# The first attention's mask: from identity products on TensorE to ScalarE copies into the score banks

### What does this kernel compute?

```python
h_q = (x @ w_q.T).reshape(b, lq, H, DH)            # 32 heads of 128
h_k = (key_value_states @ w_k.T).reshape(b, lk, H, DH)
h_v = (key_value_states @ w_v.T).reshape(b, lk, H, DH)
score = jnp.einsum('bqhd,bkhd->bhqk', h_q, h_k)
score = score + position_bias[None]
score = jnp.where(m, score, -jnp.inf)              # m: the mask, one per sequence
score = jax.nn.softmax(score, axis=-1)
score = jnp.where(m, score, 0.0)
attn = jnp.einsum('bhqk,bkhd->bqhd', score, h_v).reshape(b, lq, H * DH)
out = attn @ w_out.T
...
normalized = flat / absmax                         # NF4: blocks of 64 weights
idx = jnp.searchsorted(bounds, normalized)
dequantized = NF4_CODE[idx] * absmax
```

### What was edited?

ScalarE copies the mask into each score bank after VectorE has read the bank's last scores, and the score products add to what lies there. The copies for a head stand between ScalarE's other work while the head before is under way; only the two banks of the very first head are still filled by identity products, ahead of the loop. A new semaphore, s_masked, takes the place of s_biased in TensorE's wait.

```diff
--- before.py
+++ after.py
@@ -474,6 +474,7 @@
     s_ev = sem("s_ev")
     s_oadd = sem("s_oadd")
     s_score = sem("s_score")
+    s_masked = sem("s_masked")
     s_biased = sem("s_biased")
     s_max = sem("s_max")
     s_exp = sem("s_exp")
@@ -668,6 +669,7 @@
         @block.scalar
         def _(act):
             act.sem_inc(s_ev, N_EV - 4)
+            act.sem_inc(s_masked, 2 * GH + 2)
             act.sem_inc(s_nsign, N_NF)
             for s in (s_exp, s_pTc, s_ahi):
                 act.sem_inc(s, 2 * GH)
@@ -679,6 +681,11 @@
                 act.wait_ge(s_pj, nth(N_PJ, g, n))
                 dst = V[:, j, :] if m == "v" else (qT if m == "q" else kT)[:, half(j)]
                 act.activation(dst, M.pj[n % 4][:, :], ACT.Copy).then_inc(s_ev, 1)
+
+            def mask_in(h, g):
+                for j in range(2):
+                    act.wait_ge(s_biased, nth(2 * GH, g, 2 * h + j - 2))
+                    act.activation(M.sc[j][:, :], M.maskneg[:, half(j)], ACT.Copy).then_inc(s_masked, 1)
 
             for m in "qk":
                 for j in range(2):
@@ -734,6 +741,7 @@
                 exps(0)
                 evacuate("v", 0, 1, g)
                 nf4_signs(2)
+                mask_in(1, g)
                 for b in range(2, NB):
                     evacuate("v", 0, b, g)
                     nf4_signs(4 if b < 6 else 3)
@@ -742,6 +750,8 @@
                         exps(h - 1)
                     evacuate("q", h, 0, g)
                     evacuate("q", h, 1, g)
+                    if h > 1:
+                        mask_in(h, g)
                     nf4_signs(0 if h == 1 else 1)
                     evacuate("k", h, 0, g)
                     copy_probT(h - 1)
@@ -753,6 +763,7 @@
                 exps(3)
                 nf4_signs(1)
                 if not is_last(g):
+                    mask_in(GH, g)
                     evacuate("q", GH, 0, g)
                 nf4_signs(2)
                 if not is_last(g):
@@ -923,6 +934,8 @@
                                     lo[:, k, half(j)], k == 0, k == KT - 1)
                 mm.then_inc(s_pj, 1)
 
+            for j in range(2):
+                pe.matmul(M.sc[j][:, :], M.ident_b[:, :], M.maskneg[:, half(j)], start=True, stop=True)
             for m in "qk":
                 for j in range(2):
                     project(m, GH, j, -1)
@@ -942,11 +955,10 @@
 
                     pe.wait_ge(s_ev, nth(N_EV, g, ev_at["k", h, 1] if h else ev_at["k", GH, 1] - N_EV))
                     for j in range(2):
-                        pe.wait_ge(s_biased, nth(2 * GH, g, 2 * h + j - 2))
-                        pe.matmul(M.sc[j][:, :], M.ident_b[:, :], M.maskneg[:, half(j)], start=True, stop=False)
+                        pe.wait_ge(s_masked, nth(2 * GH, g, 2 * h + j))
                         for b in range(QUAD * j, QUAD * (j + 1)):
                             mm = pe.matmul(M.sc[j][:, in_half(b)], qT[:, tile(b)], kT[:, tile(b)], start=False,
-                                           stop=(b % QUAD == QUAD - 1))
+                                           stop=True, skip_group_check=True)
                         mm.then_inc(s_score, 1)
 
                 def transpose_probs(h):
```

### What does the profiler show before the change?

One profiled execution on the slowest core, in us unless ns is written; L12 is line 12 of the kernel. 1 busy time (PEld: TensorE's weight loads), 2 busy tenths in 40 slices (PEclk: granted clock), 3 DMA queues, 4 the chain that ended last, 5 costly groups with the idle time before them and its releaser, 6 DMA issues. The chain is left out here.

```text
span 1588.5 us, 25019 instructions
## 1 busy us (share of the span) xinstructions
PE 1475.2 (93%) x7436; PEld 1222.0 (77%) x7436; DVE 1170.4 (74%) x2090; ACT 833.3 (52%) x1938; POOL 432.2 (27%) x408
## 2 busy tenths in 40 slices
PE   3879999999999999999999998998978999699999
PEld 3668887878888878878888887877866887577677
DVE  7588898888887988988885255874545886878833
ACT  5276476575665664764754433653225896233221
POOL 4323333333243143333332200000024553133300
PEclk9889999999999999999999999999989999799999
DMA  5411210300212112113102003100004441233201
GB/s 169 162 48 47 87 59 20 112 33 32 100 53 66 53 46 86 34 46 106 40 20 73 1 30 134 54 27 1 0 27 104 97 103 49 62 100 98 64 14 40
DMA packets 66051, 99.07 MB, mean 62 GB/s; under 512 B 12848, under 2 KB 33840, under 8 KB 65840
## 3 DMA queue, kind: packets, MB, share of 16 engines
q1 hardware_dynamic: 58256, 83.16, 17.0%
q0 software_dynamic: 2240, 7.34, 1.5%
q10 hardware_dynamic: 5504, 7.93, 1.3%
HBM read 83.53 MB, written 12.78 MB: 61 GB/s over the span
## 5 line engine op out<-in xcount | busy, mean ns | idle before, releaser
L198 DVE SCALAR_TENSOR_TENSOR ncode<-nsign,ncode 128x512 f32<-128x512 bf16 (+1 forms) x462 | 374.9, 811 | 54.9 <-ACT nsign L711 22.7
L711 ACT ACTIVATE nsign<-nnorm 128x512 bf16<-128x512 f32 x420 | 249.3, 626 | 55.5 <-DVE ncode L198 48.0
L649 POOL CAST qk_hi<-raw_qk 128x512 fp32r<-128x512 f32 x62 | 42.2, 680 | 375.1 <-PE pj L912 360.7
L719 ACT ACTIVATE prob<-prob,nmax 128x128 f32<-128x128 f32 x256 | 99.2, 390 | 50.2 <-DVE nmax L827 50.2
L910 PE MATMUL pj<-v_hi,cT_hi 128*128 128x512 f32 x264 | 104.7, 397 | 6.5 <-ACT V L681 6.5
L910 PE MATMUL pj<-cT_hi,qk_hi 128*128 128x512 f32 x256 | 104.8, 409 | 0.3 <-ACT V L681 0.2
L911 PE MATMUL pj<-v_lo,cT_hi 128*128 128x512 f32 x264 | 103.7, 393 | 0.0
L910 PE MATMUL pj<-xT_hi,qk_hi 128*128 128x512 f32 x256 | 101.3, 396 | 1.8 <-POOLq L659 1.8
L912 PE MATMUL pj<-cT_hi,qk_lo 128*128 128x512 f32 x256 | 101.5, 396 | 0.0
L911 PE MATMUL pj<-cT_lo,qk_hi 128*128 128x512 f32 x256 | 100.8, 394 | 0.0
L912 PE MATMUL pj<-v_hi,cT_lo 128*128 128x512 f32 x256 | 100.6, 393 | 0.0
(11 more groups left out here) (248 smaller groups left out, 3826.7 us busy)
## 6 DMA issues: line engine op xcount, KB each, us to landing
raw_qk<-in_wqk SPq DMA_DIRECT2D x31, 512.0 KB, 3.7
raw_o<-in_wo SPq DMA_DIRECT2D x32, 256.0 KB, 2.7
nraw<-in_nf_src POOLq DMA_DIRECT2D x28, 256.0 KB, 4.0
raw_v<-in_wv SPq DMA_DIRECT2D x28, 256.0 KB, 4.2
nf_dq<-nraw ACTq DMA_DIRECT2D x28, 256.0 KB, 2.5
raw<-nf_dq SPq DMA_DIRECT2D x22, 256.0 KB, 2.9
raw_first<-in_gq SPq DMA_DIRECT2D x18, 256.0 KB, 2.6
k1d_hi<-k_dram SPq DMA_DIRECT2D x32, 128.0 KB, 2.7
```

The source lines that it names most:

```text
L198: return dve.scalar_tensor_tensor(code, sign, float(NF4_CODE[k + 1]), code, op0=ALU.min, op1=ALU.max)
L649: pool.tensor_copy(dst, src).then_inc(s_whi, 1)
L711: act.activation(nsign[:, k % 4, :], nnorm[:, c % 2, :], ACT.Sign, bias=-nf4_threshold(lev)).then_inc(s_nsign, 1)
L719: e = act.activation(prob[:, h % 2, tile(b)], prob[:, h % 2, tile(b)], ACT.Exp, bias=nmax[:, h % 2, b:b + 1], accum_out=rsum[:, h % 2, b:b ...
```

### How long did it take before?

| what | value |
|---|---|
| time, median of 3 | 1587.54 us (1587.38 to 1588.29) |
| profiled execution: its own time, its span | 1590.53 us, 1588.5 us |
| TensorE (PE) busy | 1475.2 us, 93% |
| VectorE (DVE) busy | 1170.4 us, 74% |
| ScalarE (ACT) busy | 833.3 us, 52% |
| 386 to 492 us, one turn of the loop's 106: PE, DVE, ACT busy | 104.03, 89.67, 65.92 us |
| PE's waits for DVE's normalized probabilities, 60 to 950 us | 15.1 us, 22 times |

### Faster or slower?

Run time stayed within half a per cent, down by 0.44%.

| what | before | changed |
|---|---|---|
| time, median of 12 runs each | 1587.91 us | 1581.51 us |
| range of the runs | 1585.95 to 1590.51 us | 1575.76 to 1584.72 us |
| ratio, 95% interval | | 0.9956 (0.9942 to 0.9970) |
| profiled execution: time, span | 1590.53 us, 1588.5 us | 1580.92 us, 1578.9 us |

The kernel became 0.44% faster: 7.0 us by the ratio (4.8 to 9.2 us by its interval), of the 13.6 us that the 62 products held TensorE.

What follows compares the result with a forecast made beforehand. TensorE is nearly always busy in the first attention, but VectorE's chain sets its two waits per group; head 3's products (3.0 us) plus the last group (1.7 us) give 4.7 us: 1582.9 us, between 1576.0 and 1587.5.

Steps and rivals of the forecast that it cites:

- the price of a product: First attention, ahead of every score bank: a mask product holds TensorE 0.22 us; 62 removed would give at most 13.6 us.
- what swallows it: Twice in a group TensorE waits for normalized probabilities, 1.02 and 0.23 us; VectorE sets both, so TensorE only waits longer.
- the last group: Group without codes for VectorE to work through: keeps the gain of all eight products, 1.7 us.
- the copies on ScalarE are free: 62 copies, about 0.5 us each, fit beside ScalarE's signs; if the 0.3 us margin is missed, 1590.5 us (slower: 0.07).
- ending the scores of heads 0, 1 and 2 earlier moves neither wait: In the seven groups with codes, earlier scores of these heads leave both TensorE waits in place; no gain there.
- head 3's two products: Behind the second wait, ahead of VectorE's next wait for TensorE: shorten each of seven groups by 0.43 us, 3.0 us.

### Why was the prediction nearly right, and where it was wrong?

A turn is here one pass of the loop, counted from VectorE's last wait for TensorE to the next. The main cause: the identity products are worth their full time only where VectorE does not set the end. In seven of eight groups TensorE waits twice for VectorE's normalized probabilities, and VectorE's chain of work up to there is stretched by GpSimd, which splits the attention's weights piece by piece; so of 13.6 us taken off TensorE only 7.0 us (4.8 to 9.2) came back. With GpSimd's pieces cut to 64 of 512 columns in both kernels TensorE never waits for VectorE in these turns, and the same change is worth 12.9 us (1559.21 to 1546.29 us), 1.75 us in a turn of eight products.

- **Right: the price of a product and what swallows it.** The prediction put 0.22 us on each product and said that TensorE would only wait longer for VectorE. The waits grew from 15.1 to 18.6 us.
- **Right: the last group.** The group behind the loop has no codes for VectorE to work off and was to gain the full time of all eight products, 1.7 us. It became 1.75 us shorter (88.26 to 86.51 us).
- **Right: the copies on ScalarE are free.** They take 585 ns each (median), and VectorE's levels (the steps of the quantization) behind the first pair start 22.44 us into the turn instead of 22.43. With the copies taken away and the mask left out, a turn takes 108.52 us, with them 108.50.
- **Wrong: ending the scores of heads 0, 1 and 2 earlier moves neither wait.** That took VectorE's chain for fixed. But TensorE also starts GpSimd's pieces, and these stretch VectorE instructions with two inputs in SBUF that they fall upon. The pieces came 0.5 to 1.1 us earlier into the turn, two levels went from 2.16 to 1.47 us, and the second wait ended 74.78 us instead of 75.72 us after VectorE's last wait for TensorE. With copies for heads 0 to 2 alone this stayed (74.77 us) and the kernel took 1578.5 us, where the prediction's step gives 1586 to 1587. With nothing but GpSimd's pieces started later in the changed kernel, the first wait came back (its end at 60.2 us into the turn, for 59.2 in the changed kernel's turns of 108.5 us and 59.9 before) and the second did not; the kernel took 1592.3 us, 10.8 us more, most of it in three turns in which TensorE's granted clock fell.
- **Mis-sized: head 3's two products, 0.43 us a turn.** They were to shorten the turn in full, since they stand behind the second wait. They measured 0.2 us: with copies for head 3 alone the turn went from 109.61 to 109.40 us, and the kernel to 1587.95 us (ratio 0.9994, 0.9984 to 1.0005). TensorE meets VectorE once more: by the code its fifth output product group takes the bank that VectorE's first addition frees, and in the changed kernel that group's first product starts at 489.55 us, as the first of the additions from 488.75 us ends. It and the next product start 0.34 us behind the one before where 0.23 us is the rule, together 0.23 of the 0.43 us.

So the forecast of 4.7 us, for 7.0 measured, joined two errors of opposite sign: up to 0.94 us a turn that it did not see on VectorE, and about half of head 3's 3.0 us that was not there. That it came as near as this is in part luck. The chain's part is no fixed gain. Three of the six turns of the changed kernel that lie between two such waits take 108.5 us; in two others (108.9 to 109.0 us) the second wait ended only at 75.2 us, and in one (110.55 us) the granted clock fell, as in one turn before (111.35 us). The profiled pair differs by 9.6 us: 1.5 us ahead of the six turns, 5.8 us in them, 1.75 us in the last group and 0.6 us behind it.

The timed runs differ by about 7 us only. The granted clock may be part of it: its mean was 0.976 over the changed kernel's 12 runs and 0.978 over 19 later runs of the kernel before, and the changed kernel's runs near 0.974 took about 1584 us, those near 0.980 about 1576. Whether the lower mean belongs to the change stays open: of two kernels timed beside the kernel before, the one without copies had 0.974, and the one with copies for heads 0 to 2 had 0.979 (four runs).

### What carries over to other kernels?

Before pricing work taken off a busy engine, mark in each turn the waits that remain and the last point at which the engine that ends them was itself waiting; only work behind the last such wait, or in stretches without one, can count at its full price, and only if no later step meets that engine again, as the output banks did here. Do not take the other engine's chain for fixed where a third engine's work stretches its instructions, but ask who starts the third engine's work. Here a shift of the pieces by about half a microsecond to one went with up to 0.94 us of the 1.11 us that a turn gained. The larger prize was GpSimd's pieces themselves: with pieces of 64 columns the kernel before took 29.8 us less.

### What did the runs show of the hardware?

GpSimd's pieces stretch VectorE's instructions by their operands. The addition of the bias, which reads the scores from PSUM, took 673 to 692 ns in all its 64 executions; the normalization, with both inputs in SBUF, took 683 to 1761 ns, and 683 to 816 ns with short pieces. The Trainium skill, page "SBUF — State Buffer", section "Who interferes with whom", says that a VectorE instruction with two inputs in SBUF contends with a GpSimd instruction that reads SBUF, and that one with at most one such input, outside VectorE's two-port modes, does not; this trace agrees. In the kernel before, the 44 normalizations that overlap no GpSimd instruction took 677 to 696 ns, and the slowest of the 20 others 1759 ns. The rows of the bias and the normalization in the changed kernel, then the normalization with short pieces (duration ns min/median/max, first and last start):

```profile
L835 DVE TENSOR_TENSOR prob<-sc,bias_sb x64: 673/681/692, 87.9 to 917.8; 128x512 f32<-128x512 f32 x64
...
L851 DVE TENSOR_TENSOR prob<-prob,rsum x64: 683/691/1761, 95.9 to 924.2; 128x512 f32<-128x512 f32 x64
```

```profile
L855 DVE TENSOR_TENSOR prob<-prob,rsum x64: 683/691/816, 91.1 to 889.6; 128x512 f32<-128x512 f32 x64
```

A wait of TensorE can cost more than itself. In one turn of the changed kernel TensorE idled 2.44 us before its transposes at 677.81 us, and for some 3 us behind that the granted clock was at its lower level, 1.2 GHz (0.50), then at 2.4 GHz again. That turn took 110.55 us; two other turns of the same trace have such a wait (2.48 and 2.44 us) and no fall, and take 108.98 and 108.92 us. Stretches of the changed kernel, columns as above:

```profile
675.00:677.80 2.80, 0.37 (x2) 0.00 (x0) 1.11 (x4) 2.80 (x12) 1.75 (x2) 1.00 0.00 0
677.80:679.00 1.20, 1.19 (x7) 1.01 (x8) 1.17 (x3) 1.20 (x3) 0.00 (x0) 0.76 0.00 0
679.00:680.00 1.00, 1.00 (x5) 0.90 (x4) 0.97 (x2) 1.00 (x4) 0.00 (x0) 0.50 0.00 0
680.00:681.00 1.00, 1.00 (x3) 0.74 (x3) 0.84 (x2) 1.00 (x4) 0.00 (x0) 0.50 0.00 0
681.00:682.00 1.00, 1.00 (x4) 0.79 (x3) 0.85 (x2) 0.59 (x2) 0.00 (x0) 0.58 0.00 0
682.00:683.00 1.00, 1.00 (x6) 0.81 (x5) 0.90 (x2) 0.00 (x0) 0.00 (x0) 1.00 0.00 0
```

Such a fall came in one of the six turns before and in one of six after, in three of six with GpSimd's pieces started later, and in none of the six with short pieces, where TensorE does not wait.
